# Row maxima subtracted in PSUM by TensorE, four wide exponentials a batch, and a choice of experts on eight values

## The diff under test

- The negated row maxima are split into two bf16 parts, turned by TensorE (32 x 100), copied to SBUF by ScalarE, and added to the scores in PSUM by one matmul a bank with a 0/1 selection. Then each bank has one exponential of 100x400, without bias and without a sum.
- GpSimd folds the 100 probabilities of each row to 50 and to 25; VectorE sums 25.
- TensorE turns batch s - 2 before it makes the scores of batch s. Outputs, LayerNorms and logits lie in tables of steps, mostly one output in a step.
- The high and low parts of the output and gate weights are made in steps 0 and 1 instead of before the first step.
- The choice takes the best eight of the logits first and works on 8 values a token where it worked on 32; the mask comes from one `match_replace`. The combine weights are made in `route`, by GpSimd.

```diff
+                def turn_tops(b):
+                    pe.wait_ge(parted.sem, parted.after(b))
+                    bank = take(("top", b))
+                    nc.tensor.transpose(bank[0:TOPS, 0:SEQ // 2].bitcast(BF16),
+                                        tops[:, b % 2].rearrange("p a n -> p (a n)"), core.ident_b[0:SEQ, 0:SEQ]
+                                        ).then_inc(tops_turned.sem, 1)
+
+                def shift(b):
...
+                    pe.wait_ge(tb.sem(("top", b)), tb.after(("top", b)))
+                    for j in range(HQ):
+                        nc.tensor.matmul(sbank[0:SEQ, j, 0:CH], topsT[:, b % 2, :],
+                                         select[:, j].rearrange("p m k -> p (m k)"), start=False, stop=True,
+                                         skip_group_check=True).then_inc(shifted.sem, 1)
...
-                    if s < BATCH:
-                        scores(s)
                     if old:
                         for j in range(HQ):
                             turn(b, j)
+                    if s < BATCH:
+                        scores(s)
+                    if s in SUMS_AFTER_TURN:
+                        pe.wait_ge(g_lo, 1)
+                        logit_sums(SUMS_AFTER_TURN[s])
                     if s + 1 < BATCH:
                         project_v(s + 1)
                     if c < NCH:
                         project_qk(c, i)
+                    if s < BATCH:
+                        turn_tops(s)
                     if old:
                         values(b)
+                    if s < BATCH:
+                        shift(s)
+                    for k, m in outs_at(s):
+                        pe.wait_ge(w_lo, KT + 2)
+                        output(k, m)
...
                 def exps(b, j):
-                    if j == 0:
-                        act.wait_ge(scaled.sem, scaled.after(b))
-                    if j == OWN:
-                        act.wait_ge(shifted.sem, shifted.after(b))
-                        e = own(pr[:, b % 3])
-                        nc.scalar.activation(e, e, ACT.Exp, scale=SCORE_SCALE).then_inc(powered.sem, 1)
-                        return
-                    for m in range(KT):
-                        n = HQ * m + j
-                        nc.scalar.activation(pr[:, b % 3, n, :], sbank[0:SEQ, j, m * SEQ:(m + 1) * SEQ], ACT.Exp,
-                                             bias=sm[:, b % 3, 1, n:n + 1], scale=SCORE_SCALE,
-                                             accum_out=sm[:, b % 3, 2, n:n + 1]).then_inc(powered.sem, 1)
+                    act.wait_ge(shifted.sem, shifted.after(b, j + 1))
+                    nc.scalar.activation(group(pr[:, b % 3], j), sbank[0:SEQ, j, 0:CH].rearrange("p (m k) -> p m k", m=KT),
+                                         ACT.Exp, scale=SCORE_SCALE).then_inc(powered.sem, 1)
...
+                def totals(b):
+                    pool.wait_ge(powered.sem, powered.after(b))
+                    if b:
+                        pool.wait_ge(totalled.sem, totalled.after(b - 1))
+                    nc.gpsimd.tensor_tensor(halves[:, :, :], pr[:, b % 3, :, 0:SEQ // 2], pr[:, b % 3, :, SEQ // 2:SEQ], ALU.add
+                                            ).then_inc(folded.sem, 1)
+                    pool.wait_ge(folded.sem, folded.after(b, 1))
+                    nc.gpsimd.tensor_tensor(halves[:, :, 0:SEQ // 4], halves[:, :, 0:SEQ // 4], halves[:, :, SEQ // 4:SEQ // 2],
+                                            ALU.add).then_inc(folded.sem, 1)
...
+                def choose():
+                    lg = sbank[0:SEQ, 0, 0:BATCH * NEXP].rearrange("p (b e) -> p b e", e=NEXP)
+                    dve.wait_ge(logits, 1)
+                    for b in range(BATCH):
+                        nc.vector.max(l8[:, b, :], lg[:, b, :]).then_inc(top, 1)
+                    dve.wait_ge(top, BATCH)
+                    tt(e8, l8, l8[:, :, 0:1].to_broadcast([SEQ, BATCH, TOPK]), ALU.subtract)
+                    tt(pg, lg, l8[:, :, 0:1].to_broadcast([SEQ, BATCH, NEXP]), ALU.subtract)
+                    dve.wait_ge(softened, 1)
...
+                    for b in range(BATCH):
+                        nc.vector.match_replace(cutp[:, b, :], k8[:, b, :], lg[:, b, :], 2.0 * LOWEST).then_inc(cut, 1)
+                    dve.wait_ge(cut, BATCH)
+                    ts(core.mask, cutp[:, :, :], 1.5 * LOWEST, None, ALU.is_lt)
```

More of the change, by code:

```diff
@@ L1641 @@
 NORM2_FROM = 2
[L1642 to L1652, removed]
+HB = 4
+LOWEST = -1e38
+TOPS = 2 * HEADS
+OUTS = {6: ((0, 0),), 7: ((0, 1),), 8: ((0, 2),), 9: ((0, 3),), 10: ((1, 0),), 11: ((1, 1),), 12: ((1, 2),), 13: ((1, 3),),
+        14: ((2, 0), (2, 1)), 15: ((2, 2), (2, 3)), 17: ((3, 0), (3, 1)), 18: ((3, 2), (3, 3))}
+MOMENTS = {10: 0, 14: 1, 16: 2, 18: 3}
+ROOTED = {10: 0, 14: 1, 16: 2, 18: 3}
+NORMS = {11: (0,), 12: (1,), 13: (2,), 14: (3,), 15: (4, 5), 16: (6, 7), 17: (8, 9), 18: (10, 11), 19: (12, 13),
+         20: (14, 15)}
+SUMS_AFTER_TURN, SUMS_LAST = {16: 0, 17: 1}, {18: 2, 21: 3}
 def outs_at(s):
-    return [pair_at(s, LAG, BATCH + LAG - 1)] if pair_at(s, LAG, BATCH + LAG - 1) else []
+    return OUTS.get(s, ())
 def norms_at(s):
[L1660 to L1669, removed]
+    return NORMS.get(s, ())
 def bank_uses():
@@ L1683, in bank_uses @@
             order += [("qk", c, i)]
+        if s < BATCH:
+            order += [("top", s)]
         if old:
             order += [("values", b)]
+        order += [("out", k, m) for k, m in outs_at(s)]
         if c < NCH:
@@ L1689, in bank_uses @@
             order += [("ln2", BATCH - CB + s - NORM2_FROM)]
[L1690 to L1693, removed]
+        order += [("ln", n) for n in norms_at(s)]
+        order += [("rows", k, m) for k, m in outs_at(s)]
     return order
@@ L1720, in attention1 @@
     row_saved = Slots(core, "row_saved", 2, per=16)
-    comb_saved = Slots(core, "comb_saved", 2, per=16)
-    logits, chain, softened = Steps(core, "logits"), Steps(core, "choice", per=CHOICE_STEPS), Steps(core, "gate_exp")
-    top, cut = Steps(core, "gate_top", per=CC), Steps(core, "gate_cut", per=CC)
+    logits, chain, softened = core.sem("logits"), core.sem("choice"), core.sem("gate_exp")
+    top, cut = core.sem("gate_top"), core.sem("gate_cut")
     core.xtab = nc.dram_tensor("xtab", [TOK, XCOLS], F32, kind="Internal").ap()
@@ L1744, in attention1 @@
         sm = core.sb(ctx, "sm1", [SEQ, 3, 4, HEADS], F32)
+        halves = core.sb(ctx, "half_sums", [SEQ, HEADS, SEQ // 2], F32)
+        tops = core.sb(ctx, "peak_parts", [SEQ, 2, 2, HEADS], BF16)
+        topsT = core.sb(ctx, "peak_parts_T", [TOPS, 2, SEQ], BF16)
+        head_of = core.sb(ctx, "head_of", [TOPS, HEADS], BF16)
+        select = core.sb(ctx, "head_select", [TOPS, HQ, KT, SEQ], BF16)
         pT = core.sb(ctx, "pT1", [SEQ, 2, HEADS, SEQ], F16)
@@ L1751, in attention1 @@
         alpha = core.sb(ctx, "alpha", [SEQ, 1], F32)
-        wide = core.sb(ctx, "gate_wide", [SEQ, 4, CC, NEXP], F32)
-        pg, cutp, sel, sc = (wide[:, k] for k in range(4))
+        cutp = pr[:, 0].rearrange("p n k -> p (n k)")[:, 0:BATCH * NEXP].rearrange("p (b e) -> p b e", e=NEXP)
         def spare(k, at, *shape):
@@ L1759, in spare @@
             return ap.rearrange("p (b e) -> p b e", e=shape[1]) if len(shape) == 2 else ap
[L1761 to L1770, removed]
+        pg, comb = spare(1, 0, BATCH, NEXP), spare(2, 0, BATCH, NEXP)
+        t8, kept8 = spare(3, 0, BATCH, TOPK), spare(3, 2 * BATCH * TOPK, BATCH, TOPK)
+        over_total, factor = spare(3, 4 * BATCH * TOPK, BATCH), spare(3, 4 * BATCH * TOPK + 2 * BATCH, BATCH)
+        core.gate_parts = pg, comb, t8, kept8, over_total, factor
+        top8 = pr[:, 1].rearrange("p n k -> p (n k)")[:, 0:5 * BATCH * TOPK].rearrange("p (n b e) -> p n b e", n=5, e=TOPK)
+        l8, e8, sc8, eq8, k8 = (top8[:, k] for k in range(5))
+        per_tok = core.sb(ctx, "gate_tok", [SEQ, 3, BATCH], F32)
+        best, empty, place = (per_tok[:, k, :] for k in range(3))
         row = core.sb(ctx, "row_parts", [SEQ, 2, 2, DIM], F16)
-        h = core.sb(ctx, "ln3_h", [SEQ, 2, DIM], F32)
+        h = w_f[0:SEQ, 0:HB, :]
         ln = LayerNorm(core, ctx, "ln3c", CB, banks=0)
-        ln.h = h
+        ln.h, ln.turned.depth = h, HB
         ln2 = ln_all
@@ L1794, in group @@
             return ap.rearrange("p (m j) k -> p j m k", j=HQ)[:, j]
[L1796 to L1801, removed]
         with nc.Block() as block:
@@ L1874, in scores @@
                     for j in range(HQ):
[L1875 to L1878, removed]
+                        if b:
+                            pe.wait_ge(powered.sem, powered.after(b - 1, j + 1))
                         nc.tensor.matmul(sbank[0:SEQ, j, 0:CH], core.ident_b[0:SEQ, 0:SEQ],
@@ L1932, in norm_turn @@
                     for k in range(KT):
-                        last = nc.tensor.transpose(bank[:, k * SEQ:(k + 1) * SEQ], h[:, b % 2, k * P:(k + 1) * P],
```

(206 more changed lines are left out.)

109 lines of the change are left out of this document (36 added, 73 removed).

## The program it belongs to

```python
# L1_xattn_ref: 16 heads of 32, causal, 100 queries and 100 keys
scores = jnp.einsum('bhqd,bhkd->bhqk', qh, kh) * inv_sqrt_d
scores = jnp.where(causal, scores, jnp.finfo(scores.dtype).min)
attn = jax.nn.softmax(scores, axis=-1)
out = jnp.einsum('bhqk,bhkd->bhqd', attn, vh)
...
return out @ Wout.T
# L1_ffn_ref: 32 experts, TOP_K = 8, TAU = 0.05
logits = x @ gate_weight.T
probs = jax.nn.softmax(logits.astype(jnp.float32), axis=-1).astype(logits.dtype)
topv, topi = jax.lax.top_k(probs, TOP_K)
topv = topv / jnp.clip(topv.sum(axis=-1, keepdims=True), 1e-12)
scaled = topv * layer_alpha.astype(topv.dtype)
active = scaled >= TAU
empty = ~jnp.any(active, axis=-1)
fallback = jnp.arange(TOP_K)[None, :] == jnp.argmax(scaled, axis=-1)[:, None]
active = active | empty[:, None] & fallback
routing_weights = topv * active.astype(topv.dtype)
routing_weights = routing_weights / jnp.clip(routing_weights.sum(axis=-1, keepdims=True), 1e-12)
```

## Baseline

| | before |
|---|---|
| median of 3 runs | 1860.1 us (1859.06 to 1861.29) |
| profiled execution | 1859.01 us, span 1857.4 us |
| mean granted clock of TensorE | 0.922 |
| busy share of the span | PE 87%, DVE 64%, ACT 56%, POOL 33% |
| second attention: first stage work to last logits | about 1006 to 1277 us |
| 1075 to 1126 us (51 us) | PE 38.28, DVE 35.19, ACT 34.76, POOL 8.67 us busy; clock 0.97 |
| 1126 to 1177 us (51 us) | PE 39.01, DVE 36.33, ACT 34.76, POOL 15.92 us busy; clock 0.95 |
| 1215 to 1240 us (25 us) | PE 15.86, DVE 15.43, ACT 10.26, POOL 5.14 us busy; clock 0.64 |

### Its profile

How to read it: one execution, slowest core, us unless ns; L and a number is a source line. 1 busy time by engine, 2 the same in 40 slices (tenths; PEclk the granted TensorE clock), 3 DMA queues, 4 the chain that set the end, 5 groups by cost and what they waited for, 6 DMA issues and landing times. The chain is left out here.

```text
span 1857.4 us, 35597 instructions
## 1 busy us (share of the span) xinstructions
PE 1612.3 (87%) x11892; PEld 1003.2 (54%) x11911; DVE 1193.9 (64%) x2686; ACT 1033.9 (56%) x2562; POOL 609.2 (33%) x479
## 2 busy tenths in 40 slices
PE   4789999999999979989997887774499999999993
PEld 3555656556556545555554454553366666666662
DVE  5866787787777878778696667756733333333332
ACT  2447747647637637657574767632645555555552
POOL 5614304204204200000000222311067777777772
PEclk8789999999999989999998799775599999999997
DMA  8820220210210258777685001111445655656536
GB/s 269 293 74 9 69 61 10 71 58 18 65 56 18 77 198 304 260 248 254 221 259 199 2 2 37 37 37 56 117 105 127 152 129 149 148 112 153 132 74 223
DMA packets 143332, 226.57 MB, mean 122 GB/s; under 512 B 37857, under 2 KB 93409, under 8 KB 143032
## 3 DMA queue, kind: packets, MB, share of 16 engines
q1 hardware_dynamic: 107160, 195.90, 33.3%
q0 software_dynamic: 29344, 21.29, 7.1%
q10 hardware_dynamic: 6656, 7.11, 1.1%
HBM read 175.00 MB, written 98.80 MB: 147 GB/s over the span
## 5 line engine op out<-in xcount | busy, mean ns | idle before, releaser
L2787 PE MATMUL g_ps<-ring,xT 128*128 x1572 | 300.3, 327 | 0.8 <-issue 0.6
L1051 POOL TENSOR_TENSOR pr<-pr,sm 128x1444 f32<-128x1444 f32 (+1 forms) x64 | 137.2, 2143 | 385.9 <-DVE sm L1087 385.9
L2736 POOL DMA_INDIRECT acc<-rows,slot_sources x131 | 207.8, 1586 | 105.5 <-issue 62.0
L2893 DVE SCALAR_TENSOR_TENSOR hf<-sg,g_ps 128x192 f32<-128x192 f32 x131 | 46.4, 354 | 236.6 <-ACT sg L2842 236.6
L2787 PEld LDWEIGHTS g_ps<-ring,xT 128*128 128x128 f16 x1572 | 142.7, 98 | 71.3 <-issue 4.9
L2726 POOL DMA_INDIRECT xg<-xtab,slot_sources x131 | 137.9, 1052 | 82.1 <-issue 79.6
L2809 PE MATMUL d_ps<-ring,hT 128*128 x655 | 162.8, 379 | 0.7 <-ACT hT L2855 0.7
L1081 DVE TENSOR_REDUCE sm<-s_banks 128x2 f32<-128x722 f32 (+2 forms) x128 | 97.4, 761 | 67.6 <-PE s_banks L819 65.1
L876 PE MATMUL o_bank<-cT,N_hi 128*128 128x400 f16 x512 | 130.7, 337 | 1.7 <-ACT tern_a L626 0.6
L973 ACT ACTIVATE pr<-s_banks,sm 128x361 f32<-128x361 f32 (+1 forms) x208 | 115.1, 562 | 29.3 <-DVE sm L1081 27.7
L2101 POOL MEMSET zero_row<- 128x544 f32 x1 | 0.6, 556 | 380.6 <-POOLq L1338 380.6
(11 more groups left out here) (325 smaller groups left out, 3854.7 us busy)
## 6 DMA issues: line engine op xcount, KB each, us to landing
split_f<-in_gu SPq DMA_DIRECT2D x64, 384.0 KB, 4.3
split_gu<-split_o SPq DMA_DIRECT2D x64, 384.0 KB, 3.0
ring<-split_gu SPq DMA_DIRECT2D x32, 768.0 KB
head<-in_head SPq DMA_DIRECT2D x16, 864.0 KB, 5.9
tern_w<-in_tern SPq DMA_DIRECT2D x48, 256.0 KB, 3.2
split_f<-in_down SPq DMA_DIRECT2D x32, 384.0 KB, 4.2
split_d<-split_o SPq DMA_DIRECT2D x32, 384.0 KB, 3.9
ring<-split_d SPq DMA_DIRECT2D x32, 256.0 KB
```

Source lines behind the costliest of these rows:

```text
L1051: nc.gpsimd.tensor_tensor(pr[:, s % 3, 0:n], pr[:, s % 3, 0:n], small[:, s % 3, 2, 0:n].unsqueeze(2).to_broadcast([P, n, KEYS]), ALU.mult) ...
L2736: nc.gpsimd.indirect_dma_start(out=core.acc[i % NACC][:, :], out_offset=bass.IndirectOffsetOnAxis(ap=core.sources[:, i:i + 1], axis=0), in ...
L2787: last = nc.tensor.matmul(g_ps[i % 2][:, 0:2 * INTER], xT[:, i % 2, a * KT + k, :], ring(i, (2 * k + w) * 2 * INTER, 2 * INTER), start=((k ...
```

## Measured

About level: a run takes 0.46% less time than it did.

The changed kernel took 1851.59 us, median of 20 runs, beside 1860.97 us of the kernel before, median of 20 runs: ratio 0.9954, 95% interval 0.9943 to 0.9965. It is faster by 0.46%, about 8.6 us; forecast were 39 us, and the time lies above the forecast range.

The account below looks back on a forecast made before the run. VectorE was to become the bound, near 8.5 us busy in steps of about 10.3 us. Steps 31, choice 8, start 2, less tail 2, sum to 39 us saved: 1821 us, range 1803 to 1845.

Parts of the forecast that it names:

- ScalarE gains 2.2 us a batch: Second attention: four exponentials of 100x400 (2.4 us) replace 13, less a small copy of the turned maxima; about 2.2 us gained.
- VectorE becomes the bound and a step takes 10.3 us, with TensorE's 1 us partly in gaps: Second attention: VectorE near 8.5 us busy, TensorE's transpose and four matmuls 1 us; steps 2.1 us shorter, 31 us over 15.
- The two old waits go: Second attention: turning the old batch first and one output a step remove much of TensorE's 28.1 us and VectorE's 16.5 us.
- GpSimd has room: Second attention: folding 800 and 400 elements adds about 2.1 us to GpSimd's 2.86 us a batch, staying under a step.
- The choice is 8 us shorter: Choice of experts: 17.9 us, mostly on 512 elements, becomes an estimated 10 on 128 elements, so 8 us less.
- The start gains 2 us: Before the first step: moving the making of the output weights behind the start gives about 2 us.
- The tail costs 2 us: After the second attention's steps: a tail that stays serial takes back 2 us.
- The strongest way to slower, steps of 13.5 us by the round trip of the maxima in series: Second attention: maxima, transpose, copy, subtraction, exponentials run in series, giving 13.5 us steps and 1870 us; chance of slower 0.07.

## Looking back

### Why the prediction was wrong

The direction was right, the size was not: 39 us were forecast, 8.6 measured, of which about half comes from the choice of experts. The 15 steps of the second attention gave 3.75 us by the profiles where 31 were forecast. The main cause is the subtraction of the row maxima, which the change gave to TensorE, the engine that was already the busiest. With the subtraction left out, and all else as in the change, the kernel took 1838.14 us instead of 1851.59, and its 15 steps 170.77 us instead of 182.62 (186.70 in a second profile of the changed kernel); TensorE's busy time in them was 141.06 instead of 152.01 us. That is 12 of the 27 us that the steps missed. A smaller part, 5 to 9 us, is VectorE's wait for GpSimd. With both taken out the steps took 169.57 us, 15 more than at the forecast 10.3 us a step, and 10.7 of these 15 lie in the last five steps, two of which take a group's LayerNorm statistics.

- **ScalarE gains 2.2 us a batch.** Right as work: its busy time fell from 130.95 to 95.55 us in 15 steps, 2.4 each. But it was not the bound: ScalarE was busy for 8.7 of 12.4 us a step, and TensorE for 9.8. The Trainium skill, in "Perfetto Trace Analysis", section "Optimizing Scalar/DVE Operations", says that grouping into larger operations can improve throughput if the engine is saturated. The trace agrees: the time moved little.
- **VectorE becomes the bound and a step takes 10.3 us, with TensorE's 1 us partly in gaps.** This is the step that failed. TensorE was busy for 146.59 us in the 15 steps before, 9.8 each, the most of all engines; 11 us of subtraction on top make 10.5 a step, above the 10.3 that were forecast, before any wait. After, the four steps that hold an output and neither statistics nor a LayerNorm row take 10.66 to 10.71 us with 10.53 to 10.58 of TensorE busy, at the full clock: there is no gap, and with the subtraction left out such a step took 9.82 us, 0.84 less. The mean step is 12.2 us, 10.1 of them busy and 2.0 idle, where 10.3 left next to no room for idle time. VectorE was busy for 9.4 us a step instead of the 8.5 that were forecast, and for 8.3 with the LayerNorm rows moved away from GpSimd's multiplication.
- **The two old waits go.** Right: TensorE's 28.1 us ahead of V's projection became 3.2, and VectorE's 16.5 ahead of the row additions became 0. But other waits took their place: TensorE's idle time in the 15 steps fell only from 39.8 to 30.6 us. TensorE waits 6.9 us for the parts of the maxima, and the two steps in which a group's statistics run are still long, 15.07 and 19.69 us: there ScalarE stands for 3.7 and 4.3 us at the LayerNorm's square root, which waits for VectorE's statistics, and the next batch's high parts stand behind it in its program; in the first TensorE waited 3.16 us for the low parts that follow. These steps stay at 15.07 and 18.00 with the LayerNorm rows moved, and at 14.23 and 15.64 without the subtraction. No run moved the root, so what it costs is read from the timeline and not tested.
- **GpSimd has room.** Its work fits, 5.6 us a step (the two folds took 2.6 us instead of the 2.1 that were forecast), but the prediction left out who stands beside it. VectorE's LayerNorm rows took 2.76 us where they meet GpSimd's multiplication, 0.54 where they don't. Moving them ahead of it gave 5.1 us (1850.49 to 1845.39 us, both on one chip). The Trainium skill, in "SBUF — State Buffer", section "Who interferes with whom", says that the two share a port pair: where a `tensor_scalar` or copy of VectorE runs in a mode that takes both ports, whichever of it and GpSimd's operation issues first holds the pair and the other fully blocks, and a VectorE operation with two inputs in SBUF contends with a GpSimd operation that reads SBUF. The trace agrees: the row, a `tensor_scalar`, started 0.4 us behind the multiplication and ended 0.3 us behind it, and a product of two SBUF operands of 100x4 took 2.30 us beside the multiplication and 0.16 elsewhere.
- **The choice is 8 us shorter.** Mis-sized: from its first operation to the mask 17.94 became 11.83 us, and alone in the kernel before it was worth 4.8 us (ratio 0.9974). There the same choice took 10.3 us, near the 10 that were forecast; in the changed kernel 1.5 us more went to two operations of VectorE beside GpSimd, and from the mask to the experts 52.05 became 53.51 us.
- **The start gains 2 us.** Wrong: the first maxima came 18.51 us behind the first weight copy instead of 16.66. The first exponential now waits for the round trip as well, and came 23.33 us behind it instead of 18.72.
- **The tail costs 2 us.** Wrong, in its favour: from the last maxima to the choice the trace has 61.97 us instead of 67.63.
- **The strongest way to slower, steps of 13.5 us by the round trip of the maxima in series.** It did not come: the steps took 12.2 us by the mean, and in the four steps that TensorE fills it had no wait for the maxima.

What stays open: with both costs taken out the kernel took 1832.94 us, still 12 above the forecast. Its four steps with a row of the feed-forward part's LayerNorm run at a granted clock of 0.75 to 0.84, and the long steps with statistics remain, 14.24 and 15.18 us; no run separated these two. The experts took 513.2 us in the trace after and 510.4 before, with the same code, and lay between 510 and 516 in the other traces; nothing is concluded from it.

### What to carry to other kernels

Before work is moved off one engine, add up the receiving engine's busy time a step, and take the largest sum as the least that a step can take: here TensorE had 9.8 of 12.4 us, and the smaller idle time of others was no room on it. A wait that disappears pays only down to that sum, and only if no other wait takes its place; here TensorE's idle time went from 39.8 to 30.6 us although 28.1 us of one wait had become 3.2. When GpSimd gets more to do, look at which VectorE operations have all their operands in SBUF and run beside it, and put them where GpSimd is waiting anyway; here the order alone was worth 5 to 9 us. An operation with an input in PSUM kept its time: VectorE's 128x400 low part of Q beside GpSimd's fold took 0.56 us, 0.57 on average.

### What the runs showed of the hardware

- An exponential of 100x400 straight from PSUM took 507 ns, and 602 from SBUF in place; twelve of 100x100 with a sum took 369 ns each, with a read of the sum (232 ns) that partly overlaps.
- GpSimd's fold of 100x800 values took 1.70 us by the median, against 2.86 us for a product over 100x1600: more than half for half the outputs.
- With 16.6 us less of VectorE time in the 15 steps the steps fell by 5.0 us only: in some of those freed TensorE was granted 0.77 to 0.85 of its clock, where other steps with the same work ran at 1.00. What a fall of the clock costs is seen in the timeline of the kernel after:

```profile
1075.30 0.90 PE L1933 MATMUL t_bank<-ident,w_f 100*128 100x100 f32 x4 [1.95 <-DVE qT L2171]
...
1075.99 2.87 PE L1888 MATMUL t_bank<-ident,pr 100*100 100x100 f32 x16
...
1110.52 1.78 PE L1888 MATMUL t_bank<-ident,pr 100*100 100x100 f32 x16
```

The sixteen transposes that follow a wait of 1.95 us took 2.87 us; from 1076.0 to 1078.7 the granted clock was 0.50, 1.2 of 2.4 GHz, after 1.00 ahead of the wait. The same sixteen in a step at 1.00, where TensorE had no wait, took 1.78. So a wait for VectorE cost TensorE more than its own length in that step.
